# Fusing self attention, router and experts of the first layer, and idle products at the beginnings of stages

### Which function is being tuned?

```python
def _L0_attn_ref(x, Wqkv, bqkv, Wg, bg, Wu, bu, Wd, bd, g1, b1, g2, b2):
    qkv = jnp.einsum('bsd,de->bse', x, Wqkv) + bqkv
    q, k, v = jnp.split(qkv, 3, axis=-1)
    qp, kp = jax.nn.elu(q) + 1.0, jax.nn.elu(k) + 1.0
    num = jnp.einsum('bsd,bde->bse', qp, jnp.einsum('bsd,bse->bde', kp, v))
    den = jnp.einsum('bsd,bd->bs', qp, jnp.sum(kp, axis=1))[..., None]
    x = layer_norm(x + num / (den + ATTN_EPS), g1, b1)
    gate = jnp.einsum('bsd,dh->bsh', x, Wg) + bg
    up = jnp.einsum('bsd,dh->bsh', x, Wu) + bu
    ffn = jnp.einsum('bsh,hd->bsd', jax.nn.silu(gate) * up, Wd) + bd
    return layer_norm(x + ffn, g2, b2)

def _L0_ffn_ref(x, gate_w, w1, w2):
    probs = jax.nn.softmax(xf @ gate_w.T, axis=-1)
    scores_sel = _xmoe_route(probs)      # experts up to 90% of a token's probability, at most 256 tokens an expert
    h = jax.nn.gelu(jnp.einsum('nd,efd->enf', xf, w1), approximate=False)
    y_e = jnp.einsum('enf,efd->end', h, w2)
    return jnp.einsum('ne,end->nd', scores_sel, y_e)

x = x + _L0_xattn_ref(ctx_1024, _layernorm(x), ...)
x = x + _L0_attn_ref(_layernorm(x), ...)
x = x + _L0_ffn_ref(_layernorm(x), ...)
x = x + _L1_xattn_ref(_layernorm(x), ctx_1024, mask_BxS2_bk0, ...)
x = x + _L1_attn_ref(_layernorm(x), ...)
x = x + _L1_ffn_ref(_layernorm(x), ...)
```

### Which lines change?

The two functions of the first self attention and the first experts become one program with one barrier at its end. Its buffers lie over each other in shared regions. In round i of the attention the tokens of round i-1 are normalised again, turned, and scored for the router; the first two experts' weights are split on GpSimd between the rounds. After the last round's gated products TensorE begins expert 0 on rounds 0 to 2. The router's small products are placed over experts 1 to 3, GpSimd makes its masks after the last tokens' split, and VectorE waits for them later. The gated products use the low part of z last. The rounds of the attention are written out and no longer a hardware loop. A helper `fill` issues products of the identity with itself into a bank that nobody reads; it is called at the beginnings of this stage and of the three stages behind it.

```diff
+def fill(nc, k, out, n):
+    for _ in range(n):
+        nc.tensor.matmul(out[:, 0:P], k["ident"][:, :], k["ident"][:, :])
...
@@ TensorE, the fused program
                 def gate_up(i, f):
                     if f == 0:
-                        pe.wait_ge(zT_lo, i + 1)
+                        pe.wait_ge(zT_hi, i + 1)
...
+                    for n, (w_part, z_part) in enumerate(((0, 0), (1, 0), (0, 1))):
+                        if f == 0 and z_part:
+                            pe.wait_ge(zT_lo, i + 1)
...
-                def body(i):
+                def gates_and_more(i, more):
                     turn_z(i)
-                    turn_x(i + 1)
+                    if more:
+                        turn_x(i + 1)
                     gate_up(i, 0)
                     gate_up(i, 1)
...
+                    if i:
+                        m_turn(i - 1, 2)
                     gate_up(i, 4)
-                    weights(i + 1)
+                    if i:
+                        m_logits(i - 1, 3)
+                    if more:
+                        weights(i + 1)
                     gate_up(i, 5)
...
+                fill(nc, k, bank[7], 12)
                 turn_x(0)
+                fill(nc, k, bank[7], 6)
                 pe.wait_ge(loaded, all_loaded)
...
                 weigh(0)
+                fill(nc, k, bank[7], 40)
                 pe.wait_ge(w_lo, len(W_PARTS))
...
+                for i in range(ROUNDS):
+                    gates_and_more(i, i + 1 < ROUNDS)
+                last = ROUNDS - 1
+                up(0, 0, 0, 0)
+                up(1, 0, 1, 0)
+                up(2, 0, 2, 0)
+                pe.wait_ge(down_read, ROUNDS + 1)
+                expert_down(0, 0, 0, 0, 4)
+                pe.wait_ge(h_ready, FC * ROUNDS)
+                expert_down(1, 0, 1, 0, 6)
+                pe.wait_ge(early_kept, 1)
+                m_turn(last, 4)
+                pe.wait_ge(early_kept, 2)
+                expert_down(2, 0, 2, 0, 6)
+                m_logits(last, 4)
+                up(3, 0, 3, 0)
+                up(4, 1, 0, 0)
+                pe.wait_ge(logit_sb, ROUNDS)
+                pe.wait_ge(early_kept, 3)
+                expert_down(3, 0, 3, 0, 4)
+                up(5, 1, 1, 0)
...
-                route["turn_q"](pe)
-                route["spread_q"](pe)
-                count_at = [3 * digit // 2 for digit in range(DIGITS)]
+                TURN_AT, SPREAD_AT, LAST_AT, TIED_AT = 0, (1, 1, 2, 3), 21, 22
+                COUNT_AT = [5 + 2 * digit for digit in range(DIGITS)]
+                for e in range(1, EARLY):
+                    early_expert(e, route_between(e))
...
@@ ScalarE, the fused program
                     gates(i, range(2, 4))
+                    store_hi(i, 2)
+                    if i:
+                        keep_x(i - 1, 2)
+                    gates(i, range(4, 5))
+                    if i:
+                        keep_logits(i - 1, 3)
...
@@ VectorE, the fused program
                     hidden(i, 0)
                     hidden(i, 1)
+                    if i:
+                        m_norm_stats(i - 1)
                     phis(i + 1)
                     hidden(i, 2)
+                    if i:
+                        m_norm(i - 1)
...
@@ GpSimd, the fused program
+                body(0)
+                pool.wait_ge(m_w_loaded[0], 16)
+                for piece in range(W_PIECES):
+                    split_w(0, 0, piece)
+                body(1)
+                body(2)
...
+                rest_of_x(last)
...
+                route["gpsimd"](pool)
+                rest_of_hidden(3, 1)
...
@@ norm_logits (here only the last experts use it still)
+        fill(nc, k, bank[7], 10)
         pe.wait_ge(w_loaded, 16)
         turn(0)
         for i in range(ROUNDS):
             if i + 1 < ROUNDS:
+                fill(nc, k, bank[7], 5)
                 turn(i + 1)
+            fill(nc, k, bank[7], 3)
             pe.wait_ge(turned_sb, i + 1)
...
@@ cross_attention_1
+                fill(nc, k, bank[2], 12)
                 fold_weights()
                 for at in range(PIECES):
                     if at == C:
+                        fill(nc, k, bank[2], 5)
                         pe.wait_ge(w_ready, 1)
...
@@ self_attention_1
+                fill(nc, k, bank[3], 12)
                 pe.wait_ge(norm_ready, 1)
                 for at in range(C + 4):
                     if at == C:
                         pe.wait_ge(w_loaded, 16 * 2)
                     piece(0, 0, at)
+                    fill(nc, k, bank[3], 6 if at < C else 3)
                 values(0, 0, 0)
+                fill(nc, k, bank[3], 14)
                 scores(0, 0, 0)
...
@@ experts_1 and its router
                 route["tensor"](pe)
+                fill(nc, k, bank[5], 44)
                 for t in range(TILES):
...
                 last.then_inc(list_mm, 1)
+                fill(nc, k, bank[5], 24)
                 pe.wait_ge(route["slots_ready"], 1)
...
     def tensor(pe):
+        fill(nc, k, bank, 28)
         pe.wait_ge(masks, 3)
...
@@ perceiver
-            self_attention_0(nc, a, k, x_sb, early, loaded, all_loaded)
-        experts_0(nc, a, k, x_sb)
+            attention_and_experts_0(nc, a, k, x_sb, early, loaded, all_loaded)
```

More of the change, by code:

```diff
@@ L838, in width, with __init__ @@
     return min(P, FFN - P * f)
+class Region:
+    def __init__(self, nc, ctx, name, n):
+        self.whole = ctx.enter_context(nc.sbuf_tensor(name, [P, n], F32))
+        self.at = nc.sbuf_base - 4 * n
 def prefetch_attention_0(nc, ctx, a):
@@ L869, in prefetch_attention_0, with attention_and_experts_0 @@
     return early, load, loaded, 16 * LOADS
-def self_attention_0(nc, a, k, x_sb, early, loaded, all_loaded):
+E0 = 8
+E0_FF = 256
+REACHED = 0.9
+CAP = B * S // E0
+DIGITS = 8
+CAND = P // E0
+NOT_ROUTED = 1e9
+EARLY = E0 // 2
+def attention_and_experts_0(nc, a, k, x_sb, early, loaded, all_loaded):
     ctx = ExitStack()
@@ new lines, in attention_and_experts_0 @@
+        x_region, y = Region(nc, ctx, "s0_x_region", 6 * N), sb("y", [P, G4, D])
+        w_region = early["w"]
+        V_END = 14 * N + 1032
+        ex, pos, phi = (view(exp_region, 2 * N * n, [4, N4]) for n in range(3))
+        h = both_parts(h_region, 0, [FC, N4])
+        w_gu = both_parts(up_region, 0, [2, C, FC * P])
+        w_down = both_parts(up_region, 6 * N, [FC, D])
+        hT = view(up_region, 9 * N, [FC, N4])
+        xT, xh = view(up_region, 12 * N, [C, N4]), view(up_region, 13 * N, [G4, D])
@@ new lines, in attention_and_experts_0 @@
+        v = view(up_region, 14 * N, [G4, D + 1])
+        att = view(up_region, V_END, [G4, P])
+        z, zT = view(up_region, V_END + G4 * P, [G4, D]), both_parts(up_region, N + V_END + G4 * P, [C, N4])
+        zb, sg = view(z_region, 0, [G4, D]), view(z_region, N, [2, N4])
+        out = y
+        den = sb("den", [P, G4])
+        EARLY_AT, LAST_X_AT = 0, 16 * N
+        early_y = view(up_region, EARLY_AT, [EARLY, TILES, D])
+        last_x = both_parts(up_region, LAST_X_AT, [C, N4])
+        x_parts = [[view(x_region, N * (3 * part + r), [C, N4], F32R) for r in range(ROUNDS - 1)] + [last_x[part]] for part in range(2)]
@@ new lines, in attention_and_experts_0 @@
+        m_w_at = [(w_region, C * 3 * D), (exp_region, 0)]
+        m_raw = [view(region, at, [2, C, D]) for region, at in m_w_at]
+        m_w = [[view(region, at + N * (1 + part), [2, C, D], F32R) for region, at in m_w_at] for part in range(2)]
+        m_xT = view(w_region, C * 3 * D + 3 * N, [C, N4])
+        m_h_raw = view(h_region, 0, [2, C, N4])
+        m_h = [view(h_region, 2 * N * (1 + part), [2, C, N4], F32R) for part in range(2)]
+        junk = exp_region.whole[:, 3 * N:5 * N]
+        rows_sb = z_region.whole
@@ L942, in add_out, with rest_of_h @@
                     nc.gpsimd.tensor_tensor(tiles, tiles, out[:, :, :], ALU.add).then_inc(x_added, 1)
-                def rest_of_h(i):
-                    for f in range(FC):
+                def rest_of_h(i, chunks):
+                    for f in chunks:
                         pool.wait_ge(h_hi, FC * i + f + 1)
@@ L957, in body, with rest_of_hidden, expert @@
                     add_out(i)
+                    if i:
+                        rest_of_x(i - 1)
+                def rest_of_hidden(n, par):
+                    hold(pool, passed, m_h_hi, n + 1)
+                    remainder(nc.gpsimd, m_h[1][:, par, :, :], m_h_raw[:, par, :, :], m_h[0][:, par, :, :]).then_inc(m_h_lo, 1)
+                def expert(e, nxt):
+                    for r in range(ROUNDS):
+                        rest_of_hidden(ROUNDS * e + r, r % 2)
+                        if nxt is not None:
+                            if r == 0:
+                                hold(pool, passed, m_w_loaded[nxt], 16 * ((e + 1) // 2 + 1))
+                                hold(pool, passed, m_down_mm, 2 * ROUNDS * e)
+                            split_w(e + 1, nxt, r)
                 invert(0, 0)
```

(156 more changed lines are left out.)

412 lines of the change are left out of this document (171 added, 241 removed).

### What did one profiled run look like?

How to read it: one execution, slowest core, us unless ns; L and a number is a source line. 1 busy time by engine, 2 the same in 40 slices (tenths; PEclk the granted TensorE clock), 3 DMA queues, 4 the chain that set the end, 5 groups by cost and what they waited for, 6 DMA issues and landing times. The chain is left out here.

```text
span 1889.5 us, 37372 instructions
## 1 busy us (share of the span) xinstructions
PE 1702.9 (90%) x12589; PEld 1478.5 (78%) x12590; DVE 1299.4 (69%) x3319; ACT 852.4 (45%) x1981; POOL 544.2 (29%) x618
## 2 busy tenths in 40 slices
PE   4999999999999999996899679899797899768997
PEld 4999999999999999994677478889553455458997
DVE  6888988888888888886466456445444588852332
ACT  3666666665666566663444134443232343312322
POOL 3111111111111111111233374466211456302332
PEclk8999999999999999998899869999899899958999
DMA  6122121111121121110000010000651400081110
GB/s 204 54 63 62 60 63 57 47 59 60 59 63 57 45 63 63 60 62 4 1 0 1 1 45 12 12 23 0 198 179 41 165 1 0 11 280 45 50 51 27
DMA packets 84709, 110.75 MB, mean 59 GB/s; under 512 B 10204, under 2 KB 62471, under 8 KB 84425
## 3 DMA queue, kind: packets, MB, share of 16 engines
q1 hardware_dynamic: 80890, 99.84, 16.6%
q0 software_dynamic: 2944, 8.13, 1.4%
q10 hardware_dynamic: 720, 0.79, 0.1%
HBM read 97.72 MB, written 7.21 MB: 56 GB/s over the span
## 5 line engine op out<-in xcount | busy, mean ns | idle before, releaser
L108 POOL TENSOR_SCALAR x_rstd<-x_mv 128x1 f32<-128x1 f32 (+1 forms) x71 | 19.1, 269 | 662.6 <-DVE x_mv L84 662.4
L487 ACT ACTIVATE x_e<-x_s_ps,x_neg_max 128x320 f32<-128x320 f32 x258 | 135.1, 526 | 130.1 <-DVE x_neg_max L597 128.4
L479 ACT CAST x_e_T_hi<-x_e_T_ps 128x384 fp32r<-128x384 f32 x256 | 110.3, 483 | 177.8 <-PE x_e_T_ps L326 177.8
L338 PE MATMUL x_s_ps<-x_xn_T_hi,x_qk_hi 128*128 128x320 f32 x516 | 171.7, 333 | 7.3 <-DVE x_qk_lo L124 7.1
L338 PE MATMUL x_s_ps<-x_xn_T_hi,x_qk_lo 128*128 128x320 f32 x516 | 160.5, 311 | 0.0
L338 PE MATMUL x_s_ps<-x_xn_T_lo,x_qk_hi 128*128 128x320 f32 x516 | 160.1, 310 | 0.0
L124 DVE TENSOR_TENSOR x_e_T_lo<-x_e_T_ps,x_e_T_hi 128x384 fp32r<-128x384 f32 x256 | 129.4, 547 | 23.3 <-ACT x_e_T_hi L479 23.3
L413 PE MATMUL x_u_ps<-x_e_T_hi,x_xn_hi 128*128 128x256 f32 x512 | 139.4, 294 | 0.0
L413 PE MATMUL x_u_ps<-x_e_T_hi,x_xn_lo 128*128 128x256 f32 x512 | 132.0, 280 | 0.0
L597 DVE TENSOR_REDUCE x_neg_max<-x_s_ps 128x1 f32<-128x320 f32 x258 | 120.8, 484 | 14.4 <-PE x_s_ps L338 13.2
L2681 ACT ACTIVATE m_xT<-m_bank,m_b 128x128 f32 x184 | 49.9, 382 | 148.2 <-PE m_bank L2629 148.2
(11 more groups left out here) (453 smaller groups left out, 5058.3 us busy)
## 6 DMA issues: line engine op xcount, KB each, us to landing
m_w<-L_ffn_W SPq DMA_DIRECT2D x16, 1024.0 KB, 11.2
x_wq_raw<-w SPq DMA_DIRECT2D x34, 256.0 KB, 3.5
x_wo<-w SPq DMA_DIRECT2D x33, 256.0 KB, 2.6
x_raw<-ctx SPq DMA_DIRECT2D x66, 128.0 KB, 2.0
x_wv<-w SPq DMA_DIRECT2D x32, 256.0 KB, 3.1
x_wk<-w SPq DMA_DIRECT2D x32, 256.0 KB, 2.8
x_keys_T<-ctx_T SPq DMA_DIRECT2D x4, 2048.0 KB, 9.4
x_rows<-ctx SPq DMA_DIRECT2D x4, 2048.0 KB, 14.9
```

What stands on the lines that cost most here:

```text
L108: step.wait(nc.gpsimd.tensor_scalar(rstd[:, 0:n], mv[:, 0:n, 1], EPS, 1.0, ALU.add, ALU.mult))
L338: last = nc.tensor.matmul(s_ps[:, h, 0:ALLK], qk[w_part][:, h, c, m % 2, :], xn_T[k_part][:, g, b, c, :], start=c == at == 0, stop=c == C ...
L479: nc.scalar.copy(e_T[0][:, :, h, :], e_T_ps[:, h, 0:3 * P].rearrange("p (c n) -> p c n", c=3)).then_inc(e_T_hi, 1)
L487: nc.scalar.activation(e[:, h, :], s_ps[:, h, 0:ALLK], ACT.Exp, bias=neg_max[:, h:h + 1], accum_out=total[:, h:h + 1]).then_inc(exp_ready, 1)
```

### How fast was the old version?

| what | value |
|---|---|
| time, median of 3 runs | 1899.55 us (1895.6 to 1900.18) |
| profiled execution: its time, its span | 1891.17 us, 1889.5 us |
| mean granted TensorE clock | 0.944 |
| TensorE products busy | 1702.9 us, 90% of the span |
| VectorE busy | 1299.4 us, 69% |
| ScalarE busy | 852.4 us, 45% |
| GpSimd busy | 544.2 us, 29% |

### Faster or slower?

Run time went down by 1.5%.

| what | before | after |
|---|---|---|
| time, median of 4 runs | 1899.8 us | 1868.05 us (1863.62 to 1871.74) |
| ratio to before, 95% interval | | 0.9846, 0.9824 to 0.9867 |
| span of the profiled execution | 1889.5 us | 1865.6 us |
| mean granted TensorE clock | 0.944 | 0.973 |

What follows compares the result with a forecast made beforehand. TensorE was taken as busy 90% of the span, but not at the seam where the change acts. Fusion 42 - 11 + 8 + 5 - 9 - 6 = 29 us plus fills 20 made 49 us: 1850 us, range 1822 to 1878.

Steps and rivals of the forecast that it cites:

- the overlap: First self attention into first experts: 42 us saved, less 11 returned work, 9 new wait and 6 in the loop; 16 us.
- the router's counts: First experts: counting spread over three experts instead of two removes most of 8.6 us of TensorE waits; 8 us.
- the order of operands: Gated products of the first self attention: using the low part of z later takes most of 5.7 us; 5 us.
- the idle products: Four stage beginnings: fills keep TensorE's clock at 1.00, about 7.5 us in the stretch at 1660 to 1680; 20 us together.
- The seam: Last product of first self attention to first expert product: TensorE's 42.4 us gap, 16.0 us of it one wait, goes.

### Why the gain was 31.7 us and not 49

The main cause: most of the gain that the runs can place comes from two parts, and neither is the overlap of attention and experts. The kernel before with only the router's small products placed over three experts took 1883.05 us against 1896.08, 13.0 us less. The idle products alone took 12.6 us off (1885.66 against 1898.24), and taken out of the changed kernel they cost 9 us (1877.32 against 1868.05). The overlap nets about nothing: with the router's normalisation, turning and logits put back behind the attention's loop the fused kernel took 1868.64 us, and the change 1868.05; the fused stage alone took 444.6 and 443.5 us in their traces. (The times by themselves would leave some 7 us to either side.) The forecast of 49 us was 16 for the overlap, 8 for the router's counts, 5 for the order of operands and 20 for the idle products. The overlap and the order failed, the idle products gave half, and the counts gave 5 us more than forecast for a reason that the forecast did not have. That the misses partly cancel is luck.

- **The seam.** The forecast: 42 us between the attention's last product and the first expert product go, 11 come back as work at the full clock, 9 as waits for the router's chain, 6 as extra time in the loop, so 16 are left. This step failed by its sizes: about 1 to 3 us are left. The seam did go, from 42.4 to 0.2 us. But behind the loop that is worth only 22.8 us (226.6 us from the fourth down projection to the end, against 249.3 with the work put back), since the last round's tokens still have to be normed, turned and scored there: TensorE waits 5.4 us for them, 5.7 us for the router's chain and 2.5 us for an operand from GpSimd. And the loop pays 20.1 us (145.7 against 125.6), not the 14 that the forecast's 6 us and three quarters of its 11 us make. Of that, TensorE's own part is 2.9 us a round, 1.06 us of turning and 1.85 us of logits. Waits for the router's tokens from VectorE and GpSimd are 8.4 us in three rounds, and behind the longest the clock was lower: in the last round the 12 gated products behind the wait of 4.75 us took 4.77 us at a granted clock of 0.60, and the next 12 took 3.05 us at 1.00. These rounds grew by 5.5, 3.8 and 10.8 us.
- **Why the last round grew most.** GpSimd makes the deviation of the router's tokens behind parts of expert 1's weights and of the gated outputs, and VectorE norms them behind the third and fourth gated outputs. With the deviation put first and the norm ahead of the fourth output, the wait fell from 4.75 to 1.22 us and the round from 48.9 to 42.7 us. Yet the total moved by only 1.2 us, which its interval does not tell from none: in its trace the down projection behind ran at a clock of 0.64 and took 14.3 us, not 10.1, and the wait for the router's chain was 8.0 us, not 5.7. Why the clock fell there is open.
- **The router's counts.** TensorE counts for each digit of the router's limits, and the counts wait for results of VectorE. The forecast of 8 us was these waits, 8.6 us before. They went, but the size was too small: with only these products spread over three experts the kernel before was 13.0 us faster, and the experts took 198.5 us in its trace, not 212.7. Beside the waits the clock was lower: between 1156 and 1216 us it was 0.91 in the kernel before, with TensorE busy 51.6 of 60 us, and 1.00 with the products spread, busy 59.98 of 60. The forecast had no term for the clock.
- **The low part of z used last.** z is the attention's normalised result, split into a high and a low part; the gated products now need the low part later. Forecast 5 us, gained nothing: with the router's work out of the loop, the loop took 125.6 us, and 125.3 before. The wait for z did fall, from 5.7 us for the low part to 1.7 for the high part, and the first two rounds from 44.5 to 43.7 us each. But the last round grew from 36.3 to 38.1 us. There VectorE's output of the gated products ends the wait; its instructions began 22.0 us after the round's first down product before, and 22.3 with the new order. So TensorE only waited later, 4.9 us instead of 2.1, and the 48 products behind this wait took 12.8 us at a clock of 0.88, where they took 11.3 at 1.00. That run also keeps the written-out rounds and the split of the experts' weights in the loop, which no run takes away by themselves.
- **The fills.** Forecast 20 us in four beginnings; 9 to 13 were measured. They pay where TensorE's own work set the pace at a lower clock: 4.5 to 4.9 us at the first self attention, and 7.4 us at the last experts, where the turning and the logits ran for 20 us at 0.50 without them. (Both figures compare the change with and without fills, and the kernel before with and without. Over all traces the last experts took 221.5 to 226.6 us with fills and 231.6 to 233.5 without.) They do nothing in the second cross attention (124.9 with, 125.9 without in the changed kernel; 126.0 and 125.6 in the kernel before). In the second self attention they lose: four traces with fills took 198.0 to 198.8 us, four without 193.0 to 197.1, the longer the more of the stage's first products ran at half clock. There the last 14 fills stand for 3.29 us between two products of TensorE, and GpSimd, whose operand TensorE then needs, waits for the second of them. The forecast's sum counted no time for the fills themselves.

The Trainium skill, page "TensorE: Matmul & The Clock Gate", section "HAM oscillation — how this bites in real kernels", describes products that run at the lower of the two clock levels because TensorE waited for data in front of them. This case's trace agrees: the 12 gated products took 4.77 us behind the wait of 4.75 us, and the next 12 took 3.05.

The counts and the fills together make 22 to 26 of the 31.7 us. The remaining 6 to 10 us are about what the intervals, each some 4 to 6 us to either side, leave open, and no run here gives them a cause. Most of that is not in the traces: the two profiled executions differ by 23.9 us, since that of the kernel before (1891.17 us) was faster than its median. Eleven other runs of the kernel before took 1892.09 us, at a mean granted clock of 0.946, to 1903.95 us, at 0.939.

### What carries over to other kernels?

Price an overlap at both ends: moved work costs its products, the waits for every engine that prepares them, and the products behind those waits at a lower clock; here 20 us paid for 23. Small products that depend on a chain on another engine belong as far apart as that chain is long. Here idle products paid where TensorE itself set the pace at a lower clock for long; they did nothing or lost where the clock was lower for a few products only, and where they stood in front of a product that another engine waited for.

### What did the runs show of the hardware?

- The identity products are two records each in the trace (24 for 12 calls). At the last experts, 88 of them in a row took 9.99 us, 0.11 us each; a call is thus about 0.23 us, where the forecast took up to 0.2. At that rate, an estimate, 258 calls are some 59 us of TensorE's time that must fit into waits.
- VectorE's four normalising operations took 3.78 us where GpSimd's 2.38 us addition began at the same time, and 1.68 us in the same round with GpSimd idle. Timeline of VectorE, then of GpSimd, in the changed kernel:

```profile
1037.14 1.68 DVE L100 SCALAR_TENSOR_TENSOR s_view<-s_y,s_mv,s_g 128x256 f32<-128x256 f32 x4 [1.53 <-POOL s_rstd L110]
...
1048.99 3.78 DVE L100 SCALAR_TENSOR_TENSOR s_y<-s_y,s_mv,s_g 128x256 f32<-128x256 f32 x4 [1.52 <-POOL s_rstd L110]
```

```profile
1048.92 2.38 POOL L1020 TENSOR_TENSOR s_view<-s_view,s_bd 128x1024 f32<-128x1024 f32 x1
```

  The 2.1 us lie on the chain that holds up the last round's gated products; the kernel before has them too (3.79 us), so they are no part of what the change cost. The Trainium skill, page "SBUF — State Buffer", section "SBUF: two separate sides", says that VectorE with two operands in SBUF and GpSimd lock one port for a whole instruction and do not share it; the trace agrees, 3.78 against 1.68 us.
